# Setup, routing and combination of a 2-layer gated cross-attention kernel: constants by DMA, statistics first, routed rows scattered in halves and straight to the output

## The edit

In `setup` the constant rows of the two `key_stack` tiles are no longer written by GpSimd: it writes one row of 512 elements (`tail_row`), and two DMAs spread it. The statistics of the first norm are moved ahead of the weight work on VectorE, the normed rows stay behind it. The context rows of batch 0 are loaded inside `setup`, between the two halves of the `q_stack` copies, and the wait on those copies moves from SyncE in `setup` to GpSimd in `layer0_attention`. One memset there goes behind the first product.

In the fourth block the scattered row becomes 260 elements: the residual row, its mean, its reciprocal deviation, its weight and its token number. Router logits are computed with the router as the stationary operand (8 rows out, 448 tokens wide) and turned back; the tokens are routed in two halves. The residual is stored to the output during routing. The routed rows are loaded in four parts, normed after the load and transposed in four groups, three of them behind experts 0, 2 and 4. Each expert's result is added to the residual row in SBUF and scattered to the output by token number; empty slots carry a number out of bounds. The store of expert rows, the gather and `moe_combine` are gone, and the expert loop is written out.

```diff
 # setup, SyncE
+            sp.wait_ge(consts, 4)
+            for n in range(2):
+                sp.dma_start(k.key_stack[n][PARTS:P, :, :, :].rearrange("p m b c -> p (m b) c"),
+                             k.tail_row[PARTS:P, :].unsqueeze(1).to_broadcast([P - PARTS, 3 * HPAIRS, BANK])
+                             ).then_inc(tails, 16)
             for h in range(2):
+                if h == 1:
+                    sp.wait_ge(q_full, 8)
+                    load_rows(k, sp, 0)
                 sp.wait_ge(q_read, 4 * (h + 1))
...
-            sp.wait_ge(stacked, 16 * 3 * HPAIRS)
+            sp.wait_ge(tails, 32)
 # setup, GpSimd
+            g.memset(k.tail_row[PARTS:P, :], 0.0).then_inc(consts, 1)
...
             for n in range(2):
-                tail = k.key_stack[n][PARTS:P, :, :, :]
-                g.memset(tail, 0.0).then_inc(consts, 1)
                 g.memset(k.q_diag[n][PARTS:P, :, :, :], 0.0).then_inc(consts, 1)
-                g.memset(k.key_stack[n][PARTS:PARTS + 2, :, 2, SPAN0:BANK], UP * UP).then_inc(consts, 1)
-                g.memset(k.key_stack[n][PARTS:PARTS + 1, :, 2, SPAN0:BANK], 0.0).then_inc(consts, 1)
-                g.memset(k.key_stack[n][PARTS:PARTS + 1, :, :, 0:SPAN0], UP * UP).then_inc(consts, 1)
 # setup, VectorE
+            v.wait_ge(ld_x, 32)
+            norm.statistics(v, chain)
             v.wait_ge(ld_w, 16 * (5 + HPAIRS))
...
-            v.wait_ge(ld_x, 32)
-            norm.vector(v, chain)
+            norm.rows(v, chain)
 # layer0_attention, SyncE
-            load(0)
             sp.wait_ge(full, ring.written("pro", 0, (0, "T", 2)))
-            load(1)
+            load_rows(k, sp, 1)
 # moe_route
+            sp.dma_start(k.out.rearrange("(t b) s d -> (b s) t d", b=2), k.resid[:, :, :]).then_inc(k.out_kept, 16)
...
+            sp.wait_ge(scattered, 16 * NT)
+            for q in range(GROUPS):
+                sp.dma_start(k.slots[:, 4 * q:4 * q + 4, :], k.dispatch[q * GC:(q + 1) * GC, :].rearrange(
+                    "(t p) d -> p t d", p=TT)).then_inc(k.rows_in[q], 16)
...
             for t in range(NT):
+                if t % HALF_T == 0:
+                    g.wait_ge(indices, t // HALF_T + 1)
                 g.indirect_dma_start(k.dispatch, bass.IndirectOffsetOnAxis(ap=k.put_i[:, t:t + 1], axis=0),
-                                     k.normed[:, t, :], None).then_inc(scattered, 16)
+                                     k.rows_all[:, t, :], None).then_inc(scattered, 16)
 # moe_experts, GpSimd
+            for t in range(NT):
+                g.wait_ge(mixed, t + 1)
+                g.indirect_dma_start(rows, bass.IndirectOffsetOnAxis(ap=k.slots[:, t, TOKEN_AT:ROW].bitcast(I32),
+                                                                     axis=0),
+                                     k.slots[:, t, 0:D], None, bounds_check=TOK - 1, oob_is_err=False
+                                     ).then_inc(out_done, 16)
 # moe_experts, VectorE
+            for t in range(NT):
+                if t % 4 == 0:
+                    v.wait_ge(k.rows_in[t // 4], 16)
+                v.tensor_scalar(k.normed[:, t, :], k.slots[:, t, 0:D], k.slots[:, t, MEAN_AT:MEAN_AT + 1],
+                                k.slots[:, t, RSTD_AT1:RSTD_AT1 + 1], ALU.subtract, ALU.mult
+                                ).then_inc(normalised, 1)
+            for e in range(EXPERTS):
+                v.wait_ge(expert_done, e + 1)
+                for half in range(2):
+                    t = 2 * e + half
+                    v.scalar_tensor_tensor(out=k.slots[:, t, 0:D], in0=k.bank(4 + e % 2, (0, TT), D, half * D),
+                                           scalar=k.slots[:, t, WEIGHT_AT:WEIGHT_AT + 1], in1=k.slots[:, t, 0:D],
+                                           op0=ALU.mult, op1=ALU.add).then_inc(mixed, 1)
 # build
-            moe_combine(k)
```

More of the change, by code:

```diff
@@ L339, in vector, with statistics @@
     def vector(self, v, chain):
+        self.statistics(v, chain)
+        self.rows(v, chain)
+    def statistics(self, v, chain):
         k = self.k
@@ L347, in vector, with rows @@
         v.tensor_scalar(k.var_eps[:, :], k.moments[:, :, 1], LN_EPS, None, ALU.add).then_inc(self.stats, 1)
+    def rows(self, v, chain):
+        k = self.k
         v.wait_ge(self.stats, self.norms)
@@ L419, in layer0_memory, with load_rows @@
     k.att_t = sb("att_t", [P, 2, 2, SEQ])
+def load_rows(k, sp, batch):
+    for b in range(3):
+        sp.dma_start(k.rows_raw[:, 4 * b:4 * b + 4, :],
+                     k.i["ctx"][bass.ds(batch, 1), b * STEP0:b * STEP0 + SPAN0, :].rearrange(
+                         "o (c p) d -> p (o c) d", p=CH0)).then_inc(k.rows_loaded, 16)
+    sp.dma_start(k.rows_d[:, :], k.i["ctx"][bass.ds(batch, 1), MAIN:KEYS, :].rearrange("o p d -> p (o d)")
+                 ).then_inc(k.rows_loaded, 16)
 def setup(k):
@@ L723, in layer0_attention @@
     STACKS = 12
-    CONSTS = 9
+    CONSTS = 8
     MPIECES = 3 * HPAIRS
@@ L751, in _ @@
         def _(sp):
[L752 to L760, removed]
             def stack(nb, nxt):
@@ L1120, in _, with ones_columns @@
             g.memset(k.ksq[:, 0:2, SPAN0:BANK], 0.0).then_inc(consts, 1)
-            for n in range(2):
+            def ones_columns(n):
                 g.memset(k.values[n][:, :, :].rearrange("p j (h s) -> p (j h) s", s=VW)[:, :, HD0:VW], 1.0
                          ).then_inc(consts, 1)
+            ones_columns(0)
+            for n in range(2):
                 g.memset(k.values_d[n][:, :].rearrange("p (h s) -> p h s", s=VW)[:, :, HD0:VW], 1.0
@@ L2290 @@
 assert CAP == 2 * TT
+NO_TOKEN = 1 << 20
 def moe_memory(k, s):
@@ L2297, in moe_memory @@
     k.ff = [sb(f"ff{n}", [P, FC, CAP]) for n in range(2)]
-    k.back = sb("back", [TT, NT, D])
+    k.slots = sb("slots", [TT, NT, ROW])
     k.w_router = sb("w_router", [P, DK, EXPERTS])
-    k.zeros = sb("zeros", [P, D])
+    k.logits_t = sb("logits_t", [EXPERTS, NT // 4, 4 * TT])
+    k.empty_row = sb("empty_row", [P, ROW])
     k.earlier = sb("earlier", [TT, TT], BF16)
@@ L2331, in moe_route, with turned_bank, wide_bank, logits_bank @@
     nc, i = k.nc, k.i
-    norm = k.norm.start()
-    k.dispatch = nc.dram_tensor("dispatch_scratch", (SLOTS + TOK, D), F32, kind="Internal").ap()
-    k.expert_out = nc.dram_tensor("expert_scratch", (SLOTS, D), F32, kind="Internal").ap()
+    norm = k.norm.start_rows()
+    k.dispatch = nc.dram_tensor("dispatch_scratch", (SLOTS + TOK, ROW), F32, kind="Internal").ap()
     k.w1_loaded, k.w2_loaded = k.sems("m_w1_loaded0", "m_w1_loaded1"), k.sems("m_w2_loaded0", "m_w2_loaded1")
[L2336 to L2339, removed]
+    k.rows_in = k.sems(*(f"m_rows_in{q}" for q in range(4)))
+    k.out_kept, = k.sems("m_out_kept")
+    turned, copied, T0, C0 = norm.turned, norm.copied_a, NT // 4, NT // 4
+    (ld, consts, own_p, emptied, wide_full, wide_read, logits_full, shifted, exp_done, chosen,
+     counted, indices, scattered, casts) = k.sems(*("m0_" + n for n in (
+         "ld", "consts", "own_p", "emptied", "wide_full", "wide_read", "logits_full", "shifted",
+         "exp_done", "chosen", "counted", "indices", "scattered", "casts")))
+    GROUPS, GC, HALF_T = NT // 4, 4 * TT, NT // 2
+    def turned_bank(g, c):
+        return k.bank(2 * (g % 2) + c, (0, P), GC)
+    def wide_bank(g):
+        return k.bank(4 + g % 2, (0, EXPERTS), GC)
+    def logits_bank(h):
+        return k.bank(6 + h, (0, TT), HALF_T * EXPERTS)
+    def counts_bank(h):
+        return k.bank(h, (0, TT), HALF_T * EXPERTS)
     with nc.Block() as block:
@@ L2381, in _ @@
-            last.then_inc(logits_full, 1)
-            pe.wait_ge(consts, 3)
[L2384 to L2390, removed]
@@ L2391, in _, with turn @@
-            last.then_inc(counted, 1)
+            def turn(g):
+                if g >= 2:
+                    pe.wait_ge(copied, C0 + DK * (g - 1))
+                for t in range(4 * g, 4 * g + 4):
+                    norm.wait_tiles(pe, t + 1)
+                    for c in range(DK):
+                        last = pe.transpose(turned_bank(g, c)[:, (t % 4) * TT:(t % 4 + 1) * TT],
+                                            k.normed[:, t, c * P:(c + 1) * P], k.ident[0:TT, 0:TT])
+                last.then_inc(turned, 1)
@@ new lines, in wide, with back @@
+            def wide(g):
+                pe.wait_ge(copied, C0 + DK * (g + 1))
+                if g >= 2:
+                    pe.wait_ge(wide_read, g - 1)
+                for c in range(DK):
+                    last = pe.matmul(wide_bank(g), k.w_router[:, c, :], k.normed_t[:, c, g * GC:(g + 1) * GC],
+                                     start=(c == 0), stop=(c == DK - 1))
+                last.then_inc(wide_full, 1)
+            def back(g):
+                pe.wait_ge(wide_read, g + 1)
+                for t in range(4):
+                    at = (4 * (g % 2) + t) * EXPERTS
+                    last = pe.transpose(logits_bank(g // 2)[:, at:at + EXPERTS],
```

(218 more changed lines are left out.)

145 lines of the change are left out of this document (72 added, 73 removed).

## The program it belongs to

```python
x = x + tanh(g_xattn[0]) * L0_xattn(layernorm(x), ctx)   # 16 heads; keys from 1500 context rows a batch
x = x + tanh(g_ffn[0])   * L0_ffn(layernorm(x))          # fp8-quantised gated MLP
x = x + tanh(g_xattn[1]) * L1_xattn(layernorm(x), ctx)   # 16 heads of 128
x = x + tanh(g_ffn[1])   * L1_ffn(layernorm(x))          # mixture of 8 experts, top 1

def L1_ffn(x):                                  # S = 1792 tokens, E = 8, capacity = 224 slots an expert
    gates = softmax(x @ w_gate)
    idx1 = argmax(gates)
    mask1 = one_hot(idx1, E)
    loc = cumsum(mask1, axis=0) - mask1         # how many earlier tokens chose the same expert
    mask1 = mask1 * (loc < capacity)            # later ones are dropped: they add nothing
    ...
    h = gelu(einsum('ecd,edf->ecf', dispatched, w1))         # 256 -> 1024
    expert_out = einsum('ecf,efd->ecd', h, w2)               # 1024 -> 256
    return einsum('sec,ecm->sm', combine_weights, expert_out)
```

## Baseline

| what | value |
|---|---|
| median of 3 runs | 3364.88 us |
| the profiled execution | 3366.79 us, span 3364.7 us |
| busy PE / DVE / ACT / POOL | 2898.0 / 2329.5 / 2071.5 / 1296.3 us |

### One profiled run, no edit

The page is one execution under the profiler, slowest core; times in us unless marked ns, Lnnn a source line. Parts: engine busy times, 40 slices in busy tenths (PEclk is TensorE's granted clock), DMA queues, the critical chain, the costliest instruction groups (busy, mean ns, idle before and its releaser), DMA issues. The chain is left out here.

```text
span 3364.7 us, 87950 instructions
## 1 busy us (share of the span) xinstructions
PE 2898.0 (86%) x34420; PEld 2092.7 (62%) x34420; DVE 2329.5 (69%) x3345; ACT 2071.5 (62%) x2759; POOL 1296.3 (39%) x723
## 2 busy tenths in 40 slices
PE   3599999999999999963458999999999999999566
PEld 1266666666666666642334677777777777777565
DVE  6466666666666666658875788888878888887401
ACT  1377777777777777732334666666667766666211
POOL 6122222222222222223420555555555555555211
PEclk9699999999999999985769999999999999999688
DMA  1333333333333333330014111111111111110234
GB/s 38 80 76 77 77 77 79 79 79 76 78 79 79 80 80 79 72 104 0 0 31 194 60 49 49 49 49 49 56 42 57 56 51 55 51 49 16 78 121 132
DMA packets 138185, 225.69 MB, mean 67 GB/s; under 512 B 22391, under 2 KB 98968, under 8 KB 136505
## 3 DMA queue, kind: packets, MB, share of 16 engines
q1 hardware_dynamic: 135257, 215.00, 22.4%
q0 software_dynamic: 2528, 5.12, 0.5%
HBM read 119.59 MB, written 22.21 MB: 42 GB/s over the span
## 5 line engine op out<-in xcount | busy, mean ns | idle before, releaser
L2276 POOL TENSOR_TENSOR probs_lo<-probs,probs_hi 125x896 f16<-125x896 f32 x384 | 735.7, 1916 | 658.7 <-ACT probs_hi L2095 658.7
L2089 ACT ACTIVATE probs<-shifted,mask_bias 125x896 f32<-125x896 f32 x384 | 400.2, 1042 | 404.3 <-DVE shifted L2136 380.0
L1043 DVE TENSOR_REDUCE maxima<-psum 112x1 f32<-112x496 f32 (+1 forms) x1024 | 510.1, 544 | 169.8 <-PE psum L822 166.2
L1147 POOL TENSOR_TENSOR kc<-kc,krs 128x1536 f32<-128x1536 f32 x64 | 220.4, 3444 | 745.8 <-ACT krs L980 745.8
L2200 DVE CUSTOM_DVE_ANT_0 masked<-psum,bias_row 128x1500 bf16<-128x1500 f32 x224 | 385.4, 1720 | 168.9 <-PE psum L1944 160.5
L1991 PE MATMUL psum<-rows_hi,probs_hi 125*128 125x129 f16 x2688 | 478.3, 221 | 19.3 <-DVE resid L2144 8.4
L1995 PE MATMUL psum<-rows_hi,probs_lo 125*128 125x129 f16 x2688 | 477.1, 221 | 0.0
L1993 PE MATMUL psum<-rows_lo,probs_hi 125*128 125x128 f16 x2688 | 476.3, 220 | 0.0
L2136 DVE TENSOR_TENSOR shifted<-psum,shift 125x896 f32<-125x896 f32 x384 | 417.5, 1087 | 47.8 <-PE psum L1976 47.0
L996 ACT ACTIVATE probs<-psum 124x896 f32<-124x896 f32 x384 | 355.2, 925 | 134.5 <-PE psum L808 134.5
L2095 ACT ACTIVATE probs_hi<-shifted,mask_bias 125x896 f16<-125x896 f32 x384 | 394.3, 1027 | 0.0
(11 more groups left out here) (377 smaller groups left out, 5539.0 us busy)
## 6 DMA issues: line engine op xcount, KB each, us to landing
key_stack<-key_hi SPq DMA_DIRECT2D x512, 96.0 KB
key_stack<-key_lo SPq DMA_DIRECT2D x256, 96.0 KB
rows<-in_ctx_dram SPq DMA_DIRECT2D x32, 750.0 KB
bias_row<-bias_scratch SPq DMA_DIRECT2D x32, 750.0 KB, 4.1
rows_raw<-in_ctx_dram SPq DMA_DIRECT2D x96, 248.0 KB
w<-in_L_ffn_w_dram SPq DMA_DIRECT2D x16, 1024.0 KB, 7.7
q_hi_scratch<-q_stage_hi SPq DMA_DIRECT2D x4, 1792.0 KB, 5.7
q_lo_scratch<-q_stage_lo SPq DMA_DIRECT2D x4, 1792.0 KB, 10.1
```

The lines of the kernel that those rows point to most:

```text
L1043: last = v.tensor_reduce(k.maxima[:, m, c:c + 1], k.bank(maxima_bank(m, b), (0, TT), hi - lo, lo), AX.X, ALU.max)
L2089: a.activation(k.probs[j % 2][0:CH1, :, :].rearrange("p h c -> p (h c)"), src, ACT.Exp, bias=bias, scale=SCALE1 / (UP * UP)).then_inc(p_do ...
L2276: g.tensor_tensor(k.probs_lo[j % 3][:, :], k.probs[j % 2][0:CH1, :, :].rearrange("p h c -> p (h c)"), k.probs_hi[j % 3][:, :], ALU.subtrac ...
```

## Measured

New time over old: 0.9761, so faster.

The changed kernel takes 3282.98 us (median of 4 runs, 3281.1 to 3286.42) against 3364.77 us (median of 4 runs, 3361.12 to 3365.03): a ratio of 0.9761 (95% interval 0.9744 to 0.9777), 81.8 us less.

| part of the span | before | after | less |
|---|---|---|---|
| start to the first table load of routing | 3149.37 | 3104.62 | 44.75 |
| from there to the first product of expert 0 | 80.0 | 59.0 | 21.0 |
| the 8 experts, up to the reading of the last product | 104.1 | 108.7 | -4.6 |
| from there to the end of the span | 31.2 | 6.9 | 24.3 |

The account below looks back on a forecast made before the run. The prediction held that latency rules at both ends, with the loops between untouched. Its terms, 42 (setup) + 14 - 4.5 + 24 = 75.5 us saved, gave 3289 us, range 3274 to 3306 us.

Parts of the forecast that it names:

- Setup: In setup, without GpSimd's memsets and with statistics filling the weight wait, normed rows start near 21 us, not 57.19: 36 us less.
- The hand-over to the first attention: After the barrier behind setup, the first transposes no longer wait for the load of context rows: another 6 us less.
- Routing up to expert 0: First half's indices ready 6 us earlier, first of four loads lands sooner, one transpose group precedes expert 0: together 14 us less.
- The transposes between experts: In the expert loop, three groups of transposes between experts give back 4.5 us.
- The end: Behind the last expert, two additions, two scatters and their landing take 7.5 us instead of 31.2: 24 us less.
- The feared way to end slower: Attention loops, 2700 us long, meet a lower granted clock after denser setup; three per cent costs 81 us, giving 3370 us.

## Looking back

### Why the prediction was right

**The main cause.** The kernel became 81.8 us faster because waits at its two ends went, while the loops between took the same time: in the profiled pair 44.4 us went ahead of the first attention, 21.0 us in routing and the load of the routed rows, and 24.3 us behind the last expert, and the experts took 4.6 us more. The largest single one, about 33 us, was VectorE held by GpSimd's memsets in setup: with the memsets put back alone, the changed kernel took 3316.24 us instead of 3282.98, and with the memsets back and VectorE's instructions rewritten with two inputs it took 3282.68. The new fourth block alone, with the old setup, brought 39.9 us.

**Setup: forecast were 36 us, from the end of the stall and the earlier statistics. Right, for the stated reason.** The normed rows start at 21.77 us instead of 57.19, 35.4 us sooner. With only the constants by DMA in the old kernel they start at 27.80, so 29.4 us belong to the stall and 6.0 us to the statistics moved into the wait for weights. That the order of VectorE's work was the cost is ruled out: with the statistics first and the memsets kept, the kernel lost 33 us.

The Trainium skill, SBUF — State Buffer, section Who interferes with whom, says that copies, casts and tensor_scalars in a 2-port mode contend with GpSimd, that whichever issues first keeps the shared ports for the whole instruction, and that a VectorE instruction with two SBUF inputs contends only with a GpSimd instruction that reads SBUF. This case's traces agree: beside a memset, which only writes, a copy took 19.01 us and a tensor_tensor 0.41 us. They show one thing more: the copy waited out two memsets that followed each other, and did not get in between them.

**The hand-over to the first attention: forecast were 6 us, since the context rows no longer load behind the barrier. Right.** The first transposes of these rows come 44.4 us sooner, 9.0 more than the normed rows. Of these, 2.7 us are the pace of the query products in the two profiled executions (8 of them in 5.91 and 3.25 us), which varies without the change: with the old setup and the new fourth block they took 3.25 us as well. That leaves 6.3 us. With the load of the first context rows alone put back behind the barrier, the first transposes came 4.7 us later at equal pace. The other 1.6 us were not tested; the wait for the stack copies left the barrier, and setup now ends 0.7 us behind the issue of the last of them instead of 2.0.

**Routing up to expert 0: forecast were 14 us, from logits by wide products, scatters that start 6 us sooner, four loads, and one group of transposes ahead of expert 0. The direction was right, the size off: it measured 21.0 us.** Two terms were too small. The first scatter was expected 6 us sooner and came 10.6 us sooner. With the first scatter held until the slots of both halves were written, 5.3 us of that were lost again. Of the other 5.3 us, 5.0 lie in the router products: the last logits are ready 27.7 us after the table load instead of 32.7. The wide groups of products take 2.46 us at first and then 1.67 us each, where the narrow form had 64 matmuls in 12.08 us. The granted clock differed too: 0.50 from 3170 to 3182 us in the kernel before, in which TensorE was busy with the narrow products for all of 12 us, and 0.72 and then 1.00 in the changed kernel from 3119 to 3122 and from 3122 to 3130 us. No run separates the width from the clock. Behind the first scatter 8 us were allowed for and 10.4 came: 1.8 us from the last scatter to the issue of the load, where a barrier had stood, 4.8 us from the issue of the load to the first transpose, as the first quarter lands sooner than the whole, and 3.8 us as one group of transposes instead of four precedes expert 0.

**The transposes between experts: forecast were 4.5 us given back. The sum came out, but by luck.** The experts take 4.6 us longer, but the three groups of transposes cost 0.78 us each, 2.3 us in all, half of what was forecast. The other 2.3 us, which the prediction did not have, are the first product of expert 0, 8.68 us against 6.32; its matmuls took up to 713 ns, and 352 ns once they were quick.
**The end: forecast were 24 us, from store, gathers and last additions that go. Right.** From the reading of the last product 6.9 us pass instead of 31.2: 24.3 us less. Store, barrier, 16 gathers and output became two additions and two scatters; the other 14 scatters ran beside the experts' products, which kept TensorE busy for 102.00 of 102 us. The scatters that check bounds go out 1.25 us apart, as the gathers and scatters did before.

**The feared way to end slower, a lower granted clock in the attention loops, did not come.** The granted clock from 140 to 1400 us was 1.00 after and 0.99 before, and from the first transposes of context rows to routing the two kernels differ by 0.35 us (3104.62 - 75.84 = 3028.78 against 3149.37 - 120.24 = 3029.13).

The forecast sum was 75.5 us against 81.8 measured, and routing alone brought 7 us more than its term. The profiled executions differ by more than the medians: the one before took 3366.79 us, 2.0 above its median, and the one after 3281.1, 1.9 below. Of these 3.9 us 2.7 are the query products' pace; the rest is within the spread of the runs (3281.1 to 3286.42).

### What to carry to other kernels

Where an instruction of a few hundred elements takes microseconds in VectorE's timeline, look at what GpSimd runs at its end. Beside a long memset on GpSimd, reductions, two-input instructions and copies out of PSUM ran at their usual pace here; copies and tensor_scalars from SBUF to SBUF were held until it ended. Constants can be spread by a DMA from one small row, or VectorE's instruction can be given a second input; both recovered the loss here within the spread of the runs. At a kernel's ends count barriers, round trips through DRAM and serial indirect DMAs, and move them beside work of the engine that sets the pace.

### What the runs showed that had not been expected

- A tensor_scalar with two per-partition scalars is held like a plain one: the normed rows took 15.03 us for 16 instructions beside a 10.19 us memset, 5.26 us without.
- The rewriting costs little, but not nothing: the normed rows 6.42 us instead of 5.26, the copy to q_hi 0.62 instead of 0.39 us. The normed rows are on the path: in the profiled execution the query products start 1.4 us later (33.66 instead of 32.23), and the fourth block opens 1.4 us later. The medians do not show it (3282.68 against 3282.98 us).
- The first 8 query products, the same instructions in all kernels, took between 3.25 and 6.13 us in the eight traces; the 10 us window around them shows a granted clock of 1.00 at 3.25 us (the changed kernel) as at 5.91 us (the kernel before). Where they are slow, their weight loads start 0.75 us apart at first and 0.37 us apart later, a factor of two as between the clock's two levels, though the record shows no lower one. With exactly the same setup they took 3.25 and 5.12 us. So executions of one kernel can differ by some 2 us from this alone; what decides the pace was not tested.
